# Attention and FFN on eight cores: query tiles of 128 with scores made once and probabilities transposed by DMA

## The edit

The attention works on 16 tiles of 128 queries. Scores are made once, with queries on the partitions; VectorE copies each 512 columns to `S` in SBUF and takes their maximum in the same instruction, ScalarE makes the exp of 1,024 columns at a time with the maximum as bias and the row sums as its second output, and four DMA transposes per tile give `PT`. The product has `PT` as the stationary operand and `xn` as the moving one; its result `O` has queries on the partitions and is turned by two DMA transposes per tile. GpSimd keeps the normalizing and the weight's scaling, and makes no row sums. Tile `t-1` is projected in one burst at position 6 of the 16 positions of tile `t`, and the FFN of tile `t-2` takes two matmuls at each of the positions 8 to 15. The load of VO waits for the last transpose of tile 0. The scores of tile `t+2` are made within tile `t`. The sums of |weight| go from ScalarE to VectorE. `P`, `S`, `PT` and `W` are new buffers in place of the two large `PT`.

The core of the diff, its added lines alone; what they replace is printed above, and the functions left out are the same as above with another tile index or buffer:

```diff
...
+S_AT = {(0, 7 + p): (1, 4 + p) for p in range(4)}
+S_AT.update({(0, 12 + p): (2, p) for p in range(4)})
+S_AT.update({(1, p): (2, 4 + p) for p in range(4)})
+S_AT.update({(1, 4 + p): (3, p) for p in range(8)})
+S_AT.update({(t, 1 + p): (t + 2, p) for t in range(2, NQ - 2) for p in range(8)})
+VO_POS = 6
+FF_POS = 8
+FF_LAST = NQ - 5
+WTOT_POS = 6
...
+        PT = [sb(f"PT{p}", [128, NT * 128], BF16) for p in range(2)]
+        S = sb("S", [128, NT * 128])
+        P = sb("P", [128, NT * 128], BF16)
...
+        W = sb("W", [128, DC * 1024])
...
+        O = sb("O", [128, D], BF16)
+        OT = [sb(f"OT{p}", [128, D], BF16) for p in range(2)]
...
             def load(t):
+                if t < 2:
+                    e.wait_ge(g_xn, NT)
+                elif t < NH:
+                    e.wait_ge(a_wq, t - 1)
+                else:
+                    e.wait_ge(d_o[t % NH], 16 * (t // NH))
+                e.dma_start(out=hx[t % NH], in_=xb[128 * t:128 * (t + 1), :]).then_inc(d_r[t % NH], 16)
+            def turn_p(t, q):
+                e.wait_ge(a_exp, 4 * t + q + 1)
                 if t >= 2:
+                    e.wait_ge(t_pv, 2 * t - 2)
+                e.dma_start_transpose(out=PT[t % 2][:, 1024 * q:1024 * (q + 1)].rearrange("p (c f) -> p c f", f=128),
+                                      in_=P[:, 1024 * q:1024 * (q + 1)]).then_inc(d_P[q], 16)
+            def turn_o(t, h):
+                e.wait_ge(a_o, 2 * t + h + 1)
+                if t >= 2:
+                    e.wait_ge(t_vo, t - 1)
+                e.dma_start_transpose(out=OT[t % 2][:, 512 * h:512 * (h + 1)].rearrange("p (c f) -> p c f", f=128),
+                                      in_=O[:, 512 * h:512 * (h + 1)]).then_inc(d_O[h], 16)
...
+            for q in range(4):
+                turn_p(0, q)
             load(0)
             load(1)
+            turn_o(0, 0)
+            for q in range(4):
+                turn_p(1, q)
+            for t in range(1, NQ):
+                turn_o(t - 1, 1)
+                if t >= 2:
+                    turn(t - 2)
+                if t + 1 < NQ:
+                    for q in range(4):
+                        turn_p(t + 1, q)
+                if t >= 2:
+                    load(t)
+                if 0 <= t - 3 <= FF_LAST:
+                    store(t - 3)
+                turn_o(t, 0)
+            turn_o(NQ - 1, 1)
...
                                 scalar2=nmr[:, i:i + 1], op0=OP.mult, op1=OP.add).then_inc(g_xn, 1)
+            e.wait_ge(d_P[3], 16)
             e.dma_start(out=VOc[:].rearrange("p (c f) -> p c f", f=1024),
                         in_=vo.rearrange("(c p) f -> p c f", p=128)).then_inc(d_vo, 16)
...
+            def keep_scores(t, j):
+                s = NG * t + j
+                e.wait_ge(t_s, s + 1)
+                if t:
+                    e.wait_ge(a_exp, 4 * (t - 1) + j // 2 + 1)
+                e.tensor_scalar(out=S[:, 512 * j:512 * j + 512], in0=pb[s_bank(s)][:], scalar1=1.0, scalar2=None,
+                                op0=OP.mult, op1=OP.max, accum_out=pmax[:, s:s + 1]).then_inc(v_s, 1)
+            def negmax(t):
+                e.wait_ge(v_s, NG * (t + 1))
+                e.tensor_reduce(out=nm[:, t:t + 1], in_=pmax[:, NG * t:NG * (t + 1)], axis=AX, op=OP.max,
+                                negate=True).then_inc(v_nm, 1)
...
+                if i in S_STEP:
+                    keep_scores(0, S_STEP[i])
+            keep_scores(0, NG - 1)
             negmax(0)
...
+            def row_inv(t):
+                e.wait_ge(a_exp, 4 * t + 4)
+                own(e.reduce_sum(out=rsum[:, t:t + 1], in_=esum[:, 4 * t:4 * t + 4], axis=AX))
+                settle()
+                own(e.reciprocal(out=rinv[:, t:t + 1], in_=rsum[:, t:t + 1]))
...
+            def chain(t):
+                s = tst[:, 8 * t:8 * t + 8]
+                residual(t)
+                stats(t)
+                e.wait_ge(v_mv2, t + 1)
+                if t:
+                    e.wait_ge(v_aq, t)
+                own(e.tensor_scalar(out=hn[:], in0=hx[t % NH], scalar1=s[:, 0:1], scalar2=None, op0=OP.subtract))
+                settle()
+                own(e.tensor_reduce(out=s[:, 2:3], in_=hn[:], axis=AX, op=OP.max, apply_absolute_value=True))
+                settle()
+                scales(t, 127.0)
+                rounding(t, hn[:])
...
+            for j in (2, 3, 4, 5, 6, 7, 0, 1):
+                weight_abs(j)
+            settle()
+            e.reduce_sum(out=wst[:, 0:1], in_=asum8[:], axis=AX).then_inc(v_wsum, 1)
+            for j in range(4):
+                keep_scores(1, j)
+            weight_scale()
+            for j in range(4, NG):
+                keep_scores(1, j)
             negmax(1)
+            for j in range(NG):
+                keep_scores(2, j)
+            negmax(2)
+            for t in range(1, NQ):
+                if 0 <= t - 3 <= FF_LAST:
+                    out_rows(t - 3)
+                if t + 2 < NQ:
+                    for j in range(NG):
+                        keep_scores(t + 2, j)
+                    negmax(t + 2)
+                row_inv(t - 1)
+                chain(t - 1)
+            t = NQ - 1
             out_rows(12)
+            row_inv(t)
...
+            def exps(t, q):
+                if q == 0:
+                    e.wait_ge(v_nm, t + 1)
+                if t:
+                    e.wait_ge(d_P[q], 16 * t)
+                c = slice(1024 * q, 1024 * (q + 1))
+                e.activation(out=P[:, c], in_=S[:, c], func=AF.Exp, bias=nm[:, t:t + 1],
+                             accum_out=esum[:, 4 * t + q:4 * t + q + 1]).then_inc(a_exp, 1)
+            def evict_o(t, h):
+                e.wait_ge(t_pv, 2 * t + h + 1)
+                if t:
+                    e.wait_ge(d_O[h], 16 * t)
+                e.copy(out=O[:, 512 * h:512 * h + 512], in_=pb[h][:]).then_inc(a_o, 1)
...
+            for q in range(4):
+                exps(0, q)
+            evict_o(0, 0)
+            for q in range(4):
+                exps(1, q)
+            evict_o(0, 1)
+            for j in range(3):
+                weight_quant(j)
+            for q in range(4):
+                exps(2, q)
+            evict_o(1, 0)
+            for j in range(3, 6):
+                weight_quant(j)
+            rstd2(0)
+            for q in range(4):
+                exps(3, q)
+            for t in range(2, NQ):
+                evict_o(t - 1, 1)
+                if t == 2:
+                    for j in range(6, DC):
+                        weight_quant(j)
+                evict_o(t, 0)
+                if t + 2 < NQ:
+                    for q in range(4):
+                        exps(t + 2, q)
+                rstd2(t - 1)
...
+            def scores(t, j):
+                s = NG * t + j
+                g = max(t // 4, j)
+                e.wait_ge(a_kq, g + 1 + min(g + 1, 4))
+                if s_bank_free(s):
+                    e.wait_ge(v_s, s_bank_free(s))
+                e.matmul(pb[s_bank(s)][:], xqT[0:66, 128 * t:128 * t + 128], xkT[0:66, 512 * j:512 * j + 512],
+                         start=True, stop=True).then_inc(t_s, 1)
+            def pv(t, h, kb):
+                if kb == 0 and t >= 1:
+                    e.wait_ge(a_o, 2 * t + h - 1)
+                if h == 0 and kb % 8 == 0:
+                    e.wait_ge(d_P[kb // 8], 16 * (t + 1))
+                last = e.matmul(pb[h][:], PT[t % 2][:, 128 * kb:128 * kb + 128],
+                                xn[:, 1024 * kb + 512 * h:1024 * kb + 512 * h + 512], start=(kb == 0), stop=(kb == NT - 1))
                 if kb == NT - 1:
                     last.then_inc(t_pv, 1)
...
+            def proj_out(t, c):
                 b = PAIR_OF["V", t]
                 if c == 0:
                     pair_free("V", t)
+                    if t == 0:
+                        e.wait_ge(d_vo, 16)
+                if c % 4 == 0:
+                    e.wait_ge(d_O[c // 4], 16 * (t + 1))
...
+            def ffn(t, j):
                 b = PAIR_OF["F", t]
+                if j == 0:
+                    turned(t)
+                    if t == 0:
+                        e.wait_ge(a_wq, DC)
+                    pair_free("F", t)
+                for oh in range(2):
+                    last = e.matmul(pb[b + oh][:], aqT[t % 4][:, 128 * j:128 * j + 128],
+                                    wq[:, 1024 * j + 512 * oh:1024 * j + 512 * oh + 512],
...
                 xpose(i)
                 if i >= 5 and i % 4 == 1:
                     project(i // 4 - 1)
+                if i in S_STEP:
+                    scores(0, S_STEP[i])
             project(NG - 1)
+            if NT in S_STEP:
+                scores(0, S_STEP[NT])
+            scores(0, NG - 1)
+            for j in range(4):
+                scores(1, j)
+            for t in range(NQ):
+                for pos in range(16):
+                    if (t, pos) in S_AT:
+                        scores(*S_AT[t, pos])
```

(283 more changed lines are left out.)

301 lines of the change are left out of this document (60 added, 241 removed).

## What the kernel has to compute

```
x = x + attn(layernorm(x))
x = x + ffn(layernorm(x))           # x is (4, 4096, 1024) float32

attn(x):  xq = x @ Q.T ; xk = x @ K.T              # Q, K are (64, 1024)
          scores = xq @ xk.T / sqrt(1024)          # softmax over 4096 keys
          return softmax(scores) @ (x @ VO)        # VO is (1024, 1024)
ffn(x):   w_scale = mean(|weight|) + 1e-8          # weight is (1024, 1024)
          w_quant = clip(round(weight / w_scale), -1, 1)
          a_scale = max(|x|, axis=-1) + 1e-8
          a_quant = round(clip(x / a_scale * 127, -128, 127))
          return (a_quant @ w_quant.T) * (w_scale * a_scale / 127)
```

## Where the time went without the edit

| what | value |
|---|---|
| time, median of 3 runs | 488.45 us |
| time of the profiled execution | 488.14 us |
| span of its slowest core | 486.6 us (all cores 483.9 to 486.6) |
| TensorE (PE) busy | 439.8 us, 90% |
| VectorE (DVE) busy | 267.6 us, 55% |
| ScalarE (ACT) busy | 166.3 us, 34% |
| GpSimd (POOL) busy | 207.6 us, 43%; of it row sums (L274) 138.6 us |
| chain that ended last | PE 85%, ACT 4%, issue 4%, DMA 3%, DVE 3% |
| load of VO, issue to landing | 22.5 us (one issue) |
| DMA transposes of `aq` (L211) | 14, of 1.24 us each on the queue's engine, 3.1 us from issue to landing |
| load and store of a 512 KB tile, to landing | 5.8 and 2.9 us |

### One profiled run, no edit

How to read it: one execution, slowest core, us unless ns; L and a number is a source line. 1 busy time by engine, 2 the same in 40 slices (tenths; PEclk the granted TensorE clock), 3 DMA queues, 4 the chain that set the end, 5 groups by cost and what they waited for, 6 DMA issues and landing times.

```text
span 486.6 us, 8187 instructions; the slowest of 8 cores (483.9 to 486.6 us)
## 1 busy us (share of the span) xinstructions
PE 439.8 (90%) x2394; PEld 231.0 (47%) x2434; DVE 267.6 (55%) x500; ACT 166.3 (34%) x306; POOL 207.6 (43%) x186
## 2 busy tenths in 40 slices
PE   0377876899999999999999999999999999999995
PEld 0243542344444444444444444444466766668741
DVE  2879995476887754260716243342425466654174
ACT  0477673467536561323223122323220100000040
POOL 5565571588688887635243234354430000000000
PEclk9999789799999999999999999999999999999998
DMA  7999978800000000103032121303046312222013
GB/s 190 333 322 310 274 235 204 144 2 2 0 1 3 0 1 2 22 2 108 13 97 65 44 66 43 99 11 109 0 145 225 109 22 66 66 65 67 1 43 129
DMA packets 26520, 44.29 MB, mean 91 GB/s; under 512 B 15984, under 2 KB 15984, under 8 KB 26480
## 3 DMA queue, kind: packets, MB, share of 16 engines
q1 hardware_dynamic: 25296, 41.43, 27.6%
q0 software_dynamic: 1184, 2.36, 3.4%
HBM read 34.08 MB, written 8.39 MB: 87 GB/s over the span
## 4 chain that ended last, share of the span: by engine, by line
PE 85%; ACT 4%; issue 4%; DMA 3%; DVE 3%; SPq 1%; POOLq 0%; ACTq 0%; DVEq 0%
PE pb L694 34%; PE pb L705 11%; PE pb L739 10%; PE pb L781 8%; PE pb L686 6%; PE pb L667 5%; PE pb L658 4%; PE pb L649 3%; DMA PT<-xb 3%; ACT PT L534 2%; PE pb L792 1%; SPq L196 1%; PE pb L718 1%; PE pb L751 1%; DVE tst L447 1%
## 5 line engine op out<-in xcount | busy, mean ns | idle before, releaser
L694 PE MATMUL pb<-PT,xn 128*128 128x512 bf16 x749 | 192.1, 380 | 1.9 <-ACT PT L564 0.4
L274 POOL TENSOR_TENSOR ssum<-ssum,PT 128x512 f32<-128x512 f32 x120 | 138.6, 1155 | 97.7 <-ACT PT L564 88.4
L564 ACT ACTIVATE PT<-pb 128x512 bf16<-128x512 f32 x128 | 74.4, 599 | 141.6 <-PE pb L686 141.6
L694 PEld LDWEIGHTS pb<-PT,xn 128*128 128x128 bf16 x768 | 74.8, 98 | 92.8 <-issue 9.3
L322 DVE TENSOR_REDUCE pmax<-pb 128x1 f32<-128x512 f32 x128 | 85.5, 689 | 24.4 <-PE pb L667 24.0
L392 DVE SCALAR_TENSOR_TENSOR hx<-pb,rinv,hx 128x512 f32<-128x512 f32 x20 | 14.1, 746 | 84.7 <-PE pb L739 75.4
L705 PE MATMUL pb<-PT,xn 128*128 128x256 bf16 x512 | 58.2, 273 | 0.0
L705 PEld LDWEIGHTS pb<-PT,xn 128*128 128x128 bf16 x512 | 50.1, 98 | 8.3
L739 PE MATMUL pb<-VOc,OT 128*128 128x512 bf16 x232 | 52.7, 379 | 0.4
L667 PE MATMUL pb<-xkT,xqT 66*128 66x512 bf16 x128 | 49.3, 389 | 1.9 <-ACT xqT L541 1.1
L649 PE MATMUL pb<-ident,xn 128*128 128x128 bf16 x256 | 23.7, 249 | 29.2 <-POOL xn L259 17.0
(11 more groups left out here) (87 smaller groups left out, 321.0 us busy)
## 6 DMA issues: line engine op xcount, KB each, us to landing
PT<-xb SPq DMA_DIRECT2D x32, 512.0 KB, 8.0
hx<-xb SPq DMA_DIRECT2D x16, 512.0 KB, 5.8
y<-hx SPq DMA_DIRECT2D x10, 512.0 KB, 2.9
PT<-wt SPq DMA_DIRECT2D x8, 512.0 KB, 5.0
y<-PT SPq DMA_DIRECT2D x5, 512.0 KB, 2.9
VOc<-vo POOLq DMA_DIRECT2D x1, 2048.0 KB, 22.5
y<-PT SPq DMA_DIRECT2D x2, 256.0 KB, 2.0
KQT<-kq POOLq DMA_DIRECT2D x1, 256.0 KB, 10.0
```

Of the source, the lines that this page charges most:

```text
L274: e.tensor_tensor(out=acc, in0=first, in1=PT[n % 2][:, 512 * kb:512 * kb + 512], op=OP.add).then_inc(g_sum, 1)
L564: e.activation(out=PT[n % 2][:, 512 * kb:512 * kb + 512], in_=pb[2 + kb % 2][:], func=AF.Exp).then_inc(a_exp, 1)
L694: last = e.matmul(pb[c % 2][:], xn[:, 1024 * kb + 128 * c:1024 * kb + 128 * c + 128], PT[n % 2][:, 512 * kb:512 * kb + 512], start=(kb == ...
```

## Measured

The edit saved 3.9% of the run time.

The changed kernel takes 469.17 us (median of 4 runs, 468.16 to 470.36), 0.961 times the kernel before (95% interval 0.957 to 0.964). The forecast was 459 us, range 449 to 476: right in direction and range, 10 us too low. In some executions the cores of one die run at a lower granted clock and take longer; the ratios and intervals leave these out, the medians do not.

What follows compares the result with a forecast made beforehand. TensorE was taken to bound the kernel where the change acts; start 84, matmuls 347, small gaps 3, stalls 6 and end 19 summed to 459 us, range 449 to 476.

Steps and rivals of the forecast that it cites:

- Products start near 84 us: First stage: the first product was to come near 84 us instead of 88.3, as VectorE loses 24 of 32 maxima.
- only 4 us of 16 are won because ScalarE binds next: First stage: VectorE loses 16 us of maxima, but 4 us was taken as gain, ScalarE's evictions binding next.
- 1,604 matmuls up to the last projection, 347 us: TensorE after the first product: about 1,604 matmuls of 512 columns left, 347 us, products priced the same with operands exchanged.
- The 27 us named as taken off the path: TensorE's path: the 126 second scores after the start are removed, 27 us at 0.216 us for each 512 columns.
- Seven transposes a tile hide: Each tile: seven transposes, a load and a store take some 15 us of DMA time, hidden in 22.5 us.
- The rival by which transposes do not overlap each other: Each tile: DMA takes 28 us against TensorE's 22.5, about 525 us in all; slower had chance 0.08.
- Stalls only at the start: Opening: tile 1's transposes land about 2 us late and VO about 4 us late; no other stalls.
- VectorE's score copies, which were to hide: Each tile: VectorE's scores, chain and output rows, some 16 us, were to hide.
- The end, 19 us: After the last projection: one chain as before, 16 us from centring, with residual and statistics before it 19 us.
- where 6 stood: Opening: the sum's term of 6 us for stalls at the start, from tile 1's transposes and VO.
- small gaps: After the first product: a term of 3 us in the sum for small gaps.

## Review

### Why the prediction was right in direction and 10 us low

The kernel got faster because TensorE, which no wait on another engine or a DMA holds from 138 us to the last projection, has less to do. On the slowest core, from first product to end, it goes through 1,652 matmuls of 512 columns instead of 1,758 (narrower ones counted by their columns): 106 x 0.216 = 22.9 us; the row-sum and row-maximum groups and one group of transposes are some 4.7 us more. With the remaining score matmuls made twice, a tile took exactly their 1.73 us more and the kernel 490.4 us instead of 469.2; with GpSimd's row sums cut to one add in 31, the kernel before stayed as it was (488.7 against 487.9 us). The first product also comes 4.8 us sooner (83.5 against 88.3). About 14.7 us were given back in the opening, from the first product to some 144 us: the changed kernel lost 18 us there to waits and to a lower clock, the kernel before some 3, 2 of them to the clock (0.56 granted from 88.3 to 93.0 us). Some 2 us were won at the end: 4.8 + 22.9 + 4.7 - 14.7 + 2 = 19.7 us, the difference of the spans.

Step by step:

- **Products start near 84 us, because VectorE has 24 maxima less.** 83.5 on the slowest core. That VectorE's work there delays the first product is shown: with 24 such maxima put back, in another order, it came at 91.5 us instead of 81.7 (medians of the cores). How much of the gain is due to them stays open, since that is more than the 5.6 us by which the change moved it; that only 4 us of 16 are won because ScalarE binds next was not tried, so the hit on 84 is in part luck.
- **1,604 matmuls up to the last projection, 347 us, operands exchanged at the same price.** Right: 22.48 us for the 104 matmuls of a tile, and 365.2 us from first product to last projection, less the 18 us below. The 27 us named as taken off the path were not all won: 20 score matmuls moved from the first stage to behind the first product, which the count of 1,604 holds.
- **Seven transposes a tile hide.** Right: DMA share 0.61 of a tile, 13.7 us against a forecast of 15, median landing 3.3 us. The rival by which transposes do not overlap each other (525 us) fell: four are issued in 5.4 us and each still lands in 3.3.
- **Stalls only at the start: tile 1's transposes 2 us late, VO 4 us late.** The stalls were at the start, but what they are and their size failed. TensorE never waited for VO itself. It waited for the transposes: issued while VO's load was in flight, they landed after 10.4 us, and TensorE stood 6.7 us. With one eighth of VO loaded that wait was gone and the kernel took 460.7 us; with VO loaded before the transposes of tile 0 instead, those landed after 10.3 us and the kernel took 467.7 us. The other 3.4 us of waiting are for VectorE's score copies, which were to hide: they do from 138 us on, but in tile 2 TensorE stood 2.9 us, because VectorE's residual and quantization of tile 0 (128.9 to 136.7 us) come before its score copies of tile 4.
- **What the sum had no term for: the clock.** Behind the waits of 4.6, 6.7 and 2.9 us TensorE ran on at a granted clock of 0.73 to 0.88 in the windows' mean, part of it at the lower of its two levels (1.2 of 2.4 GHz, a matmul each 0.43 us), and some 7.5 us more went by (8 with the last matmul's end in each stretch, as in the sum below). With useless matmuls in the waits, 24 products took 5.34 instead of 7.98 us. The products as a whole took only 4.5 us less, as the 2.6 us won in tile 0 were waited out before tile 1: from the first product to the first of tile 1 it took 24.1 us with them and 24.2 without (medians of the cores). That matmuls behind a long wait for a DMA start slow is also what the Trainium skill says in "TensorE: Matmul & The Clock Gate", section "HAM oscillation — how this bites in real kernels". The trace agrees: behind the first of these waits a product took 0.33 us on average instead of 0.216.
- **The end, 19 us.** 18.1: the last projection ends at 448.8 of 466.9.

Waits and clock were 18 us where 6 stood, small gaps next to 0 where 3 stood, start and end 1.4 us less, and the median time is 2.3 us above the profiled span, which the sum had left out: 459 + 12 - 3 - 1.4 + 2.3 = 469.

### What to carry to other kernels

In a stage where one engine's fixed order is full, price a change by what it takes out of that order; work removed elsewhere was worth nothing there (GpSimd's row sums), though it can be in another stage (VectorE's maxima in the first). A DMA that is short when alone should be priced beside whatever bulk load is in flight when it is first needed, above all at the seam of two stages: 10.4 us here instead of 3.3. And price a wait of a few us on TensorE twice, once for itself and once for the slow matmuls behind it: waits of 4.6, 6.7 and 2.9 us were followed by losses of 2.6, 1.8 and 3.0 us. But a loss ahead of a wait for something else is not lost a second time; it only shortens that wait.

### What the runs showed of the hardware

- Beside GpSimd's converting load of VO (f32 to bf16, 2 MB written, 20 us) DMA transposes nearly stood still: in 4.2 us 244 packets of the load and none of theirs, in the next 5.5 us 412 to 272, landing after 10.4 us (1,024 columns) and 13.7 us (512) instead of 3.3 and 2.5. With the load put before tile 0's transposes it was the same there: 338 packets to none in 4.5 us. Two plain 512 KB loads kept pace: from 88 to 94.3 us 221 packets of VO to 272 of their queue. "DMA: Bandwidth & Descriptors" of the Trainium skill, section "Queues, rings and completion order", has each DMA engine take turns, packet by packet, between the queues it has work for. The plain loads agree with that. The transposes had no turn in those 4.2 us; whether their packets were ready by then no trace here shows.
- An idle time of 2.9 us on TensorE was followed by 3.0 us of loss to the slower clock; one of 1.6 us by none. With idle times of 2.5 us on two cores, one ran on slowly and the other did not.
- A DMA transpose takes 1.24 us on the issuing queue, but up to 4.97 us while VO's load was in flight (6.0 with the load put before tile 0's transposes).
